# The scan of a gated delta layer: state held in blocks of four heads in place of blocks of two

**Trace summary.** The page is one execution under the profiler, slowest core; times in us unless marked ns, Lnnn a source line. Parts: engine busy times, 40 slices in busy tenths (PEclk is TensorE's granted clock), DMA queues, the critical chain, the costliest instruction groups (busy, mean ns, idle before and its releaser), DMA issues.

```text
span 1367.1 us, 34171 instructions
## 1 busy us (share of the span) xinstructions
PE 1184.5 (87%) x14831; PEld 756.0 (55%) x14868; DVE 751.3 (55%) x1593; ACT 541.5 (40%) x941; POOL 322.2 (24%) x433
## 2 busy tenths in 40 slices
PE   7988999989889999999796875666767699999998
PEld 5654222322222226677363664555555599999997
DVE  4366999779879702223659594556545731212121
ACT  2214778667567772222664642312111211111111
POOL 3214100554821204001222401342100240000100
PEclk9999999999999999997868566555555899999999
DMA  9862201201200025000000000000003459988882
GB/s 328 224 177 94 80 31 46 47 21 44 51 20 29 22 73 190 1 0 1 0 2 0 3 4 3 4 5 5 5 5 128 154 205 392 346 307 296 285 300 80
DMA packets 71120, 137.04 MB, mean 100 GB/s; under 512 B 9337, under 2 KB 44988, under 8 KB 65084
## 3 DMA queue, kind: packets, MB, share of 16 engines
q1 hardware_dynamic: 67100, 122.50, 26.9%
q0 software_dynamic: 3872, 12.37, 2.4%
HBM read 108.53 MB, written 27.17 MB: 99 GB/s over the span
## 4 chain that ended last, share of the span: by engine, by line
PE 68%; DVE 14%; issue 6%; POOL 4%; ACT 3%; DMA 3%; SPq 0%; POOLq 0%; DVEq 0%; ACTq 0%
PE ps L1630 12%; PE ps L1287 7%; PE ps L1274 7%; PE ps L1643 6%; PE ps L1215 5%; PE ps L1337 4%; PE ps L1348 4%; DVE arena L1884 3%; PE ps L1227 3%; PE ps L1552 2%; PE ps L1531 2%; DVE arena L1886 2%; DVE arena L1685 2%; PE ps L1519 1%; PE ps L1433 1%
## 5 line engine op out<-in xcount | busy, mean ns | idle before, releaser
L1685 DVE TENSOR_REDUCE arena<-ps 128x1 f32<-128x512 f32 x512 | 327.2, 685 | 58.9 <-PE ps L1215 56.6
L955 ACT ACTIVATE arena<-ps 128x1024 f32<-128x1024 f32 x256 | 248.0, 1022 | 74.4 <-PE ps L1274 74.3
L1630 PE MATMUL ps<-arena 128*128 128x128 f32 x1472 | 168.2, 274 | 1.8 <-issue 1.3
L1630 PEld LDWEIGHTS ps<-arena 128*128 128x128 f32 x1472 | 167.8, 192 | 3.4 <-issue 1.7
L1287 PE MATMUL ps<-arena 128*32 128x512 f32 x1024 | 138.4, 613 | 0.6 <-ACT arena L955 0.6
L1274 PE MATMUL ps<-arena 98*128 98x512 bf16 (+1 forms) x479 | 134.2, 386 | 3.3 <-ACT arena L955 0.7
L1215 PE MATMUL ps<-arena 64*128 64x512 bf16 (+2 forms) x508 | 115.9, 393 | 9.5 <-DMA arena<-q_rest 5.7
L1215 PEld LDWEIGHTS ps<-arena 64*128 64x128 bf16 (+2 forms) x512 | 29.0, 93 | 160.5 <-DVE arena L1685 132.4
L1142 ACT ACTIVATE arena<-ps 128x256 f32<-128x256 f32 x92 | 35.4, 385 | 205.0 <-PE ps L1630 205.0
L2074 DVE TENSOR_TENSOR arena<-ps,arena 128x256 f32<-128x256 f32 x92 | 39.1, 425 | 138.6 <-ACT arena L1142 138.6
L698 POOL TENSOR_TENSOR rstd<-var_eps,minus_half 128x1 f32<-128x1 f32 x64 | 38.7, 605 | 246.8 <-DVE var_eps L1671 246.7
(11 more groups left out here) (247 smaller groups left out, 1704.3 us busy)
## 6 DMA issues: line engine op xcount, KB each, us to landing
arena<-in_ew SPq DMA_DIRECT2D x23, 2048.0 KB, 8.9
arena<-in_ew SPq DMA_DIRECT2D x23, 1024.0 KB, 11.2
arena<-in_x_t SPq DMA_DIRECT2D x4, 2048.0 KB, 14.5
xs_dram<-arena POOLq DMA_DIRECT2D x1, 5911.0 KB, 20.5
arena<-xs_dram SPq DMA_DIRECT2D x1, 4626.0 KB, 24.5
q_main<-arena SPq DMA_DIRECT2D x8, 512.0 KB, 6.2
arena<-q_main SPq DMA_DIRECT2D x8, 512.0 KB, 7.0
av_dram<-arena SPq DMA_DIRECT2D x16, 256.0 KB, 2.0
```

The source lines that it names most:

```text
L955: act.activation(prob[:, n % 2, 2 * g:2 * g + 2, :], ps[:, 2 * g:2 * g + 2, :], ACT.Exp, scale=DH ** -0.5).then_inc(exp_out, 1)
L1630: mm = pe.matmul(ps[:, m, (2 * half + i) * ET:(2 * half + i + 1) * ET], ew1[:, slot, c, col:col + P], xst[:, t % 2, c, :], start=(c == 0), ...
L1685: dve.tensor_reduce(mxq[:, m % 2, half, qt, c:c + 1], ps[:, bank, :], AX.X, ALU.max).then_inc(max_out, 1)
```

**Timings so far.**

| what | value |
|---|---|
| median of 3 runs | 1371.34 us (1369.77 to 1373.28) |
| profiled execution | 1369.11 us, span 1367.1 us |
| TensorE busy over the span | 1184.5 us (87%) |
| the scan in the span | 864 to 980 us: 116 us, 32 steps |
| busy in the scan: TensorE, weight loads, VectorE, ScalarE, GpSimd | 74.38, 61.13, 72.03, 29.21, 43.71 us |
| granted TensorE clock in the scan | 0.50 of full speed |
| DMA in the scan | 5 GB/s |
| queue q8, kind "instruction", whole span | 117 packets, 1.92 MB |
| `s_dec` on GpSimd (L858, 64 elements a partition) | 299 ns each; one of 256 elements (L862) 730 ns |

**Computes.**

```python
def step(state, inp):                      # state: b, H, 16, 16
    q_t, k_t, v_t, a_t, b_t = inp
    state = a_t[..., None, None] * state
    stored = jnp.einsum('bhij,bhj->bhi', state, k_t)
    delta = b_t[..., None] * (v_t - stored)
    state = state + jnp.einsum('bhi,bhj->bhij', delta, k_t)
    return state, jnp.einsum('bhij,bhj->bhi', state, q_t)
_, outs = jax.lax.scan(step, state0, (qT, kT, vT, aT, bT))
```

**Modification.** The 128 rows of the state are read in two blocks of 64 rows (four heads) in place of four of 32 rows. The state and its decayed copy get a further index `r` and twice the width (128 columns for each sequence in place of 64), since half of each block of 64 rows is zero. The read (L1519) becomes 8 matmuls a group of 64 rows and 64 columns, in place of 16 of 32 rows and 32 columns. The increment keeps its 16 matmuls a group, and writes into that quarter of the wider PSUM rows that its heads own; the rest of those rows is set to zero once, before the scan. The result of the read, and so the `xo` operation, keeps its size.

```diff
-        state, s_at = view(at - NT * 4 * NH, [B, 2, 2, DH])
-        s_dec, s_at = view(s_at, [B, 2, 2, DH])
+        state, s_at = view(at - NT * 4 * NH, [B, 2, 2, 2, DH])
+        s_dec, s_at = view(s_at, [B, 2, 2, 2, DH])
...
-                            ins = pool.tensor_tensor(s_dec[:, b], state[:, b], f.unsqueeze(1).unsqueeze(3).broadcast_to([P, 2, 2, DH]), ALU.mult)
+                            ins = pool.tensor_tensor(s_dec[:, b].rearrange("p a r e x -> p (a r) e x"), state[:, b].rearrange("p a r e x -> p (a r) e x"),
+                                                     f.unsqueeze(1).unsqueeze(3).broadcast_to([P, 4, 2, DH]), ALU.mult)
...
-                def halves(v):
-                    return v.rearrange("p (a e x) -> p a e x", a=2, e=2)
+                def four_heads(v, hh):
+                    return v.rearrange("p (r e a x) -> p e a r x", r=2, e=2, a=2)[:, hh]
+                def own_block(v, r, hh):
+                    return v.rearrange("p (a r e x) -> p r e a x", a=2, r=2, e=2)[:, r % 2, hh]
...
-                        for r in range(4):
+                        for rr in range(2):
+                            rows = slice(64 * rr, 64 * rr + 64)
                             for hh in range(2):
                                 for b in (2 * g, 2 * g + 1):
-                                    mm = pe.matmul(ps[32 * b:32 * b + 32, r, 32 * hh:32 * hh + 32],
-                                                   wq_t5[32 * r:32 * r + 32, t, hh, par, b, :], state[32 * r:32 * r + 32, b, :, hh, :],
+                                    mm = pe.matmul(four_heads(ps[32 * b:32 * b + 32, rr, 0:P], hh),
+                                                   wq_t5[rows, t, hh, par, b, :], state[rows, b, :, :, hh, :],
                                                    start=True, stop=True, skip_group_check=True)
...
-                                    mm = pe.matmul(halves(ps[32 * r:32 * r + 32, 4 + b, 0:64])[:, :, hh, :],
+                                    mm = pe.matmul(own_block(ps[32 * r:32 * r + 32, 4 + b, 0:P], r, hh),
...
+                dve.wait_ge(wq_act, NT)
+                dve.wait_ge(wq_dve, NT // 2)
+                step(dve.memset(ps[:, 4:8, 0:P], 0.0))
...
-                                                 scalar=half_mask[own, par:par + 1], in1=ps[own, 0:4, 0:64], op0=ALU.mult, op1=ALU.add
+                                                 scalar=half_mask[own, par:par + 1], in1=ps[own, 0:2, 0:P], op0=ALU.mult, op1=ALU.add
...
-                                out=state[:, bs, a_half].rearrange("p b e x -> p b (e x)"), in0=ps[:, 4 + 2 * g:6 + 2 * g, 32 * a_half:32 * a_half + 32],
-                                scalar=half_mask[:, a_half:a_half + 1], in1=s_dec[:, bs, a_half].rearrange("p b e x -> p b (e x)"),
+                                out=state[:, bs, a_half].rearrange("p b r e x -> p b (r e x)"), in0=ps[:, 4 + 2 * g:6 + 2 * g, 64 * a_half:64 * a_half + 64],
+                                scalar=half_mask[:, a_half:a_half + 1], in1=s_dec[:, bs, a_half].rearrange("p b r e x -> p b (r e x)"),
```

More of the change, by code:

```diff
@@ L184, in build @@
         rnorm, at = view(at, [NT, 2 * NH])
-        state, s_at = view(at - NT * 4 * NH, [B, 2, 2, DH])
-        s_dec, s_at = view(s_at, [B, 2, 2, DH])
+        state, s_at = view(at - NT * 4 * NH, [B, 2, 2, 2, DH])
+        s_dec, s_at = view(s_at, [B, 2, 2, 2, DH])
+        assert s_at <= at, s_at
         dt_bias, at = view(at, [NH])
@@ L1957, in _ @@
                             dve.wait_ge(comb_ok, t - 1)
-                        dve.scalar_tensor_tensor(out=xo[own, n % 4, :].rearrange("p (r x) -> p r x", r=4),
-                                                 in0=u_tok[own, t, :].rearrange("p (r x) -> p r x", r=4),
-                                                 scalar=half_mask[own, par:par + 1], in1=ps[own, 0:4, 0:64], op0=ALU.mult, op1=ALU.add
+                        dve.scalar_tensor_tensor(out=xo[own, n % 4, :].rearrange("p (r x) -> p r x", r=2),
+                                                 in0=u_tok[own, t, :].rearrange("p (r x) -> p r x", r=2),
+                                                 scalar=half_mask[own, par:par + 1], in1=ps[own, 0:2, 0:P], op0=ALU.mult, op1=ALU.add
                                                  ).then_inc(xo_ok[g], 1)
```

**Outcome.** Change in run time: -1.3%.

The changed kernel takes 1354.78 us (median of 4 runs, 1353.51 to 1356.29), against 1372.31 us (1369.77 to 1374.64) before: ratio 0.9873, 95% interval 0.985 to 0.9896, so 17.5 us less.

What follows compares the result with a forecast made beforehand. It took late-arriving TensorE instructions to bound the scan, 3.63 us a step; at 3.0 us, 32 x 0.63 = 20 us less, about 1 us more for zeroing, giving 1352 us, between 1342 and 1366.

Steps and rivals of the forecast that it cites:

- The figure of 3.0 us a step: Scan: each of 32 steps takes 3.0 us after the change in place of 3.63, 20 us less in all.
- The cause, instructions that come late: Scan, TensorE's 30.6 us pause: blocks of about 256 instructions take roughly 3.7 us to arrive; 192 would allow 2.8 us.
- The rival, a fixed pause for each block: Scan: pause is a fixed cost per block, wider work eats the gain, kernel about 1376 us; slower given chance 0.07.
- The read's cost on TensorE: Read in each scan step: 32 records in place of 64, 0.86 us in place of 1.03.
- The wider operations: Scan: VectorE's four state operations 66 ns more each, 0.26 us a step; GpSimd's `s_dec` about 0.44 us each, fitting beside.
- a need of 2.8 us: Scan step: VectorE full for about 3.05 and 2.1 us in turn; with its waits a step needs about 2.8.
- an allowance of 0.2 us: Scan step: supply and need don't mesh perfectly, so 3.0 us is taken over the 2.8 us of each.
- VectorE's busy time: Scan: VectorE full for about 3.05 and 2.1 us in alternate steps, combine adding two 496 ns operations every second step.
- The zeroing: Setting PSUM rows to zero before the scan: about 1 us more.

**Why the prediction was right.**

I forecast 1352 us, between 1342 and 1366, and 1354.8 us was measured. The main cause is the one that was forecast: before the change the scan was as long as TensorE's instructions took to arrive. A step of 128 matmuls and 128 weight loads took 3.71 us, with 30.6 us of pauses in which TensorE waited for nothing but its next instruction. With 192 instructions a step the pause before the same matmuls fell to 0.6 us and the scan from 115.8 to 97.3 us. With the reads alone cut up into the old small ones again, the wide state left in place, the kernel took 1371.6 us, the time of before, and 23.8 us of the pauses were back. It is the count of instructions that does it, and not TensorE's work: one large matmul added at the end of each step of the changed kernel (4 instructions, 31.9 us of TensorE over the scan) made the scan 100.7 us, and 32 small overlapping ones in its place (128 instructions, 38.5 us) made it 142.0 us, with 34.0 us of the pauses.

The figure of 3.0 us a step, and with it the 1352 us, was in part luck, as told below.

Point by point:

- The cause, instructions that come late, at about 3.7 us for 256. A step took 3.71 us for 256 before, 3.69 us with the reads cut up again, and 4.57 us, or 3.66 for 256, when small overlapping matmuls raised it to 320 instructions. The instruction queue moved 31 packets in 116 us before, 23 in 97 us after, 39 in 143 us with 320 instructions a step. The Trainium skill, in "Runtime: NRT & Kernel Launch", section "Instruction fetch mechanics", says that instructions are refilled in blocks of 16 KiB, 256 instructions; the 16.4 KB a packet of this trace agree. The same section calls the cost of crossing a block "mostly hidden"; by that the scan would have had almost no pauses, and here 30.6 us of 116 stood open, so on that point the measurement decides. No run tells whether the 3.7 us are the latency of one block or the rate of the queue.
- The rival, a fixed pause for each block however fast it is used up, which would have ended at 1376 us. It falls by the trace after: 23 packets in the scan, and 0.6 us of pauses. It falls again by the changed kernel with 16 slow small matmuls more a step, all on one tile: 256 instructions a step again and 31 packets, but a step of 3.88 us, and not one such pause.
- The read's cost on TensorE. I took 0.86 us a step in place of 1.03 us. Uninterrupted, in the first step, it took 0.73 us. It can't be the main cause: 0.29 us less a step is 9 us over the scan at most, and no run shows that any of it counted while the pauses stood.
- The wider operations. For VectorE's state operations I took 66 ns more each; they went from 280 to 345 ns, 65 more. GpSimd's decay of the state (`s_dec`) went from 299 to 411 ns, where I had said 440. With both back at the old width (half of the updates left out) the kernel took 1347.9 us and the scan 90.2 us: of the 25.6 us that fewer instructions alone bring (115.8 - 90.2) the width costs 7.1. I estimate 4.0 us of them for the state operations, two of them on a group's chain in each step as forecast, and 2.9 us for something that I had not forecast: combine, which VectorE runs every second step, took 1.29 us in place of 0.88 seven times. With the supply still in charge the width cost nothing: reads cut up, wide operations, 115.2 us.
- The step of 3.0 us. 32 of them are 96 us, and the scan took 97.3 us (3.11 us for each full step). The sum was a need of 2.8 us and an allowance of 0.2 us because supply and need would not mesh. The supply took next to nothing, 0.6 us of pauses in the whole scan; the need was the term that was too small. VectorE's busy time was right (3.05 and 2.1 us in turn, 2.58 in the mean; 83.0 us in the scan, 2.59 a step), its waits were not: TensorE's read, the `xo` operation (VectorE adds the chunk's own values), TensorE's increment and VectorE's state operation follow one another, and combine, about 0.9 us or more, stands among them. A step takes 2.62 us without combine and 3.79 us with it in the first half of the scan, 3.38 us in the second. So the allowance made up for the need by luck. Before, combine ran during a pause that was there anyway, so that it cost nothing.
- The zeroing, taken as 1 us: `xo` of the first step starts 1.72 us after the first read (870.93 to 872.65) in place of 1.00 us (864.15 to 865.15). 0.7 us.
- From scan to kernel. The scan lost 18.5 us and the median 17.5 us. In the profiled executions the spans differ by 12.8 us only: the scan begins 6.8 us later after (870.9 against 864.1), of which 3.4 us stand already at 639 us into the span, far ahead of the change, where the seven traces of changed kernels differ among themselves by 5.0 us (638.1 to 643.1). What follows the scan is 1.1 us shorter after. The stage just before the scan took 75.8 us in the one trace of before (its first to last small matmul) and 77.9 to 79.0 us in all seven traces of changed kernels. Either the profiled execution of before was a quick one there (it took 1369.1 us, 3 us under its median), or the changed kernels lose 2 to 3 us ahead of the scan. For the first speaks the kernel with the reads cut up: 78.3 us in that stage, and yet the median of before. It was not settled.

**What to carry to other kernels.**

Where a stage consists of many short matmuls, count its instructions and divide: if TensorE pauses with nothing awaited at the same place in each round, and the round lasts, as here, about 3.7 us for every 256 matmuls and weight loads, then merging matmuls pays, even into ones of which half the product is thrown away, and the time of the other engines counts for nothing: VectorE's and GpSimd's doubled width left the scan at 115.2 us. The same kernel has such pauses in the stages on either side of the scan, 13.9 us between 785 and 862 us and 16.3 us between 981 and 1043 us of the trace before, and the second kept its 16.4 us after the change; fewer instructions there were not tried. Once the pause has gone, those engines' chains set the round, and the work that had hidden in the pause (here combine, the extra VectorE work of every second step, and the doubled width, 7.1 us) comes onto the path: price the change by the larger of supply and chain, not by the pause alone. A filler used to test such a thing must itself be cheap, so its tiles have to alternate.

**What the runs showed of the hardware that was not expected.**

Small fp32 matmuls that all stand on one 32x32 tile and write to one place in PSUM come only every 55 ns: 1994 records of 2 columns took 109.9 us. Turned over four tiles, and with them over four places, 1984 records of the same kind kept TensorE busy for 38.5 us, 19 ns each. The granted clock was 0.50 in both scans. No run parts the tile from the place in PSUM.

Combine (VectorE's extra work of every second step) became slower though nothing in it changed. Its instructions after the change, and in the kernel with narrow state operations:

```profile
L1956 DVE SCALAR_TENSOR_TENSOR arena<-arena x32: 471/481/929, 878.9 to 969.6; 128x256 f32<-128x256 f32 x32
```

```profile
L1955 DVE SCALAR_TENSOR_TENSOR arena<-arena x32: 475/482/488, 877.7 to 961.6; 128x256 f32<-128x256 f32 x32
```

The median is the same, but after the change single ones take up to 929 ns. In the changed kernel's timeline combine starts at 904.58 us and its two instructions take 1.29 us; they overlap a GpSimd multiplication of 0.73 us (904.46 to 905.19) that ends later than it used to, because the wider decay of the state goes ahead of it on GpSimd. Before the change the overlap was shorter (909.48 to 909.75 us) and the pair took 0.95 us. Later in the scan, where that multiplication is no longer run, the pair takes 0.88 us and a step with combine 3.38 us (933.98 to 937.36) in place of 3.79:

```profile
933.98 1.20 PE L1526 MATMUL ps<-arena 64*32 64x64 f32 x32 [0.28 <-DVE arena L1980]
...
935.78 0.88 DVE L1956 SCALAR_TENSOR_TENSOR arena<-arena 128x256 f32<-128x256 f32 x2
...
937.36 1.18 PE L1526 MATMUL ps<-arena 64*32 64x64 f32 x32 [0.60 <-DVE arena L1980]
```

The Trainium skill, in "SBUF — State Buffer", section "Who interferes with whom", says that a VectorE instruction with two SBUF inputs contends with a GpSimd instruction that reads SBUF; combine has two such inputs, and the trace agrees. The same section calls the contention "an exclusive lock"; the pair grew by 0.41 us, less than the 0.61 us for which the GpSimd instruction ran on after combine had started (904.58 to 905.19), so the traces here show a part of it only. It was not tried apart: no run took the GpSimd multiplication away.
